# A one-core language-model tower: another order of the opening, projection passes spread over more slots, and one tile instead of two fetched by quads

### Which function is being tuned?

```python
# x: (4, 1024) token ids below 168; table: (168, 512); all weights 512 x 512; 16 heads of 32
def reference(x, table, Wq, Wk, Wv, Wp, weight, bias):
    h = softmax(table, axis=1)[x]                       # (4, 1024, 512)
    n = layernorm(h)
    q, k, v = (split_heads(n @ W.T) for W in (Wq, Wk, Wv))
    scores = q @ k.T / sqrt(32), causal mask
    h = h + merge_heads(softmax(scores) @ v) @ Wp.T
    scale = mean(abs(weight))
    w_t = clip(round(weight / (scale + 1e-10)), -1, 1) * scale
    return h + layernorm(h) @ w_t.T + bias
```

### What does the change do?

The first tile alone is fetched by quads. The projection passes go four to a slot: the 12 passes over three slots in place of two, the 8 passes over two in place of one. One of the four transpose banks becomes a third bank for the projections. In the opening the passes are put in another order: the values are computed before the last quad of scores, into banks of their own; the spreading of the values waits for the values alone, and is read back in three pieces, over three slots; the reach of the values is taken from SBUF, one slot earlier; the reduction over partitions stands ahead of the last quad's fetch; the sums of the feed-forward weight move to later slots.

```diff
-    H_AT = {OL_AT + 1: range(0, 4), OL_AT + 2: range(4, 12)}
-    N_AT = OL_AT + 3
+    H_AT = {OL_AT + 1: range(0, 4), OL_AT + 3: range(4, 8), OL_AT + 4: range(8, 12)}
+    N_AT = OL_AT + 5
...
-    Y_AT = {XL_AT + 2: range(0, 8)}
+    Y_AT = {XL_AT + 2: range(0, 4), XL_AT + 3: range(4, 8)}
...
-    OUT_AT = XL_AT + 3
+    OUT_AT = XL_AT + 4
...
-    NROW, NRING, NWT = 3, 4, 4
+    NROW, NRING, NWT, NTL = 3, 3, 4, 3
...
-    HI_AT, WP_AT, TERN_AT = 7, 9, 16
-    QUAD_TILES = 2
+    WF_AT, HI_AT, WP_AT, TERN_AT = 3, 7, 9, 17
+    QUAD_TILES = 1
...
-        tl = [pb("tl0"), pb("tl1")]
+        tl = [pb(f"tl{i}") for i in range(NTL)]
+
+        score_banks = ring + [tl[2]]
...
             for q in range(QUADS):
+                if q == QUADS - 1:
+                    pool.wait_ge(s_amax, 4)
+                    nc.gpsimd.partition_all_reduce(gmax[:].rearrange("p a b -> p (a b)"),
+                                                   amax[:].rearrange("p a b -> p (a b)"), P, ABSMAX).then_inc(s_gmax, 1)
                 pool.wait_ge(s_quad[q], 16)
                 for t in range(QUAD_TILES):
                     fetch_quad(t, q)
-            pool.wait_ge(s_amax, 3)
-            nc.gpsimd.partition_all_reduce(gmax[:].rearrange("p a b -> p (a b)"), amax[:].rearrange("p a b -> p (a b)"),
-                                           P, ABSMAX).then_inc(s_gmax, 1)
...
-                if n < 2:
-                    keep_v(n)
-                if n == 2:
-                    sum_wf(KC - 1)
+                if n == 0:
+                    keep_scores(3)
+                    keep_v(0)
+                if n == 1:
+                    keep_v(1)
+                if 0 <= n - WF_AT < KC:
+                    sum_wf(n - WF_AT)
...
                 if n == 0:
-                    reach_of_wp()
-                if n == 2:
+                    keep_scores(3)
+                if n == 1:
                     reach_of_v()
                     scale_up()
-                if n == 3:
-                    make_v_blocks()
+                    make_ones()
+                    make_v_blocks(0)
+                if n in (2, 3):
+                    make_v_blocks(n - 1)
+                if n == 4:
                     normalize_probs()
...
+            queries(3)
+            values(0)
+            score_quad(3)
+            values(1)
...
-                pe.wait_ge(s_vt, 4)
-                pe.wait_ge(s_amax, 3)
-                pe.wait_ge(s_ln, 2 * TPB)
+                pe.wait_ge(s_kt, QUADS)
+                pe.wait_ge(s_qt, QUADS)
+                if r == 2:
+                    pe.wait_ge(s_s_dve, 2 * QUADS)
+                for k in range(8 * r, min(8 * r + 8, NB)):
...
+                    pe.wait_ge(s_vt, 2 * (h1 // HQ // 2) + 2)
...
                 if n == LA:
-                    place_values()
-                    for step in range(STEPS):
-                        transpose(0, 1, step)
+                    for r in range(3):
+                        place_values(r)
...
-                    wait(pe, s_out, t - 1)
+                    wait(pe, s_out, t + 1 - NTL)
```

More of the change, by code:

```diff
@@ L358, in keep_scores @@
                     nc.scalar.copy(by_id[:, :, HQ * g + a, :],
-                                   ring[a][0:TH, 0:2 * T].rearrange("p (c t) -> p c t", c=2)).then_inc(s_s_act, 1)
+                                   score_banks[a][0:TH, 0:2 * T].rearrange("p (c t) -> p c t", c=2)).then_inc(s_s_act, 1)
             def sum_wf(c):
@@ L366, in _ @@
             keep_k(0)
[L367 to L374, removed]
+            keep_k(1)
+            keep_scores(0)
+            for e in (6, 7, 8):
+                take_log(e)
+            keep_k(2)
+            keep_scores(1)
+            for e in (9, 10, 11):
+                take_log(e)
+            keep_k(3)
+            keep_scores(2)
+            for e in (12, 13, 14, 15):
+                take_log(e)
             def keep_v(r):
                 act.wait_ge(s_v_ps, r + 1)
-                pair = av[r][:, 0:2 * T].rearrange("p (g t) -> p g t", g=2)
+                pair = tl[r][:, 0:2 * T].rearrange("p (g t) -> p g t", g=2)
                 nc.scalar.copy(v_t[:, 2 * r:2 * r + 2, 0:T], pair).then_inc(s_vt, 1)
@@ L408, in _ @@
                     wait(act, s_h, t - 1)
-                    nc.scalar.copy(o_hi[:, t % 2], tl[t % 2][:].rearrange("p (c i) -> p c i", c=KC)).then_inc(s_ohi, 1)
+                    nc.scalar.copy(o_hi[:, t % 2], tl[t % NTL][:].rearrange("p (c i) -> p c i", c=KC)).then_inc(s_ohi, 1)
                 if (t := tile_at(n, XT_AT)) is not None:
@@ L412, in _ @@
                     wait(act, s_y, t - 1)
-                    nc.scalar.copy(x_hi[:, t % 2], tl[t % 2][:].rearrange("p (c i) -> p c i", c=KC)).then_inc(s_xhi, 1)
+                    nc.scalar.copy(x_hi[:, t % 2], tl[t % NTL][:].rearrange("p (c i) -> p c i", c=KC)).then_inc(s_xhi, 1)
         @block.vector
@@ L454, in _ @@
             nc.vector.tensor_copy(lnt_t[:, 2:4, :], av[1][:, 0:2 * T].rearrange("p (c t) -> p c t", t=T)).then_inc(s_lntt_d, 1)
-            for c in range(3, TPB):
+            for c in range(3, 6):
                 one_hot(c)
@@ L471, in keep_scores @@
                     nc.vector.tensor_copy(by_id[:, :, HQ * g + a, :],
-                                          ring[a][0:TH, 0:2 * T].rearrange("p (c t) -> p c t", c=2)).then_inc(s_s_dve, 1)
+                                          score_banks[a][0:TH, 0:2 * T].rearrange("p (c t) -> p c t", c=2)).then_inc(s_s_dve, 1)
             fixed = {"ops": 0}
@@ L484, in fix, with reach_of_wp @@
                 nc.vector.tensor_tensor(log, log, line, ALU.min).then_inc(s_lcount, 1)
+            def reach_of_wp(half):
+                dve.wait_ge(s_wp, 16)
+                nc.vector.tensor_reduce(amax[:, 0, half:half + 1], wp[:, 2 * half:2 * half + 2, :].rearrange("p c n -> p (c n)"),
+                                        AX.X, ALU.max, apply_absolute_value=True).then_inc(s_amax, 1)
             keep_q(0)
+            one_hot(6)
+            one_hot(7)
             fix(0, 0, 2, 3)
[L488 to L491, removed]
+            keep_scores(0)
+            keep_q(1)
+            reach_of_wp(0)
+            keep_scores(1)
+            keep_q(2)
+            reach_of_wp(1)
+            keep_scores(2)
+            keep_q(3)
             dve.wait_ge(s_ident, 5)
             nc.vector.tensor_scalar(first[:], second[:], -1.0, 1.0, ALU.mult, ALU.add).then_inc(s_one, 1)
[L495 to L498, removed]
             def reach_of_v():
@@ L502, in reach_of_v @@
                     dve.wait_ge(s_vt, 2 * r + 2)
-                    nc.vector.tensor_reduce(amax[:, 1, r:r + 1], av[r][:, 0:2 * T], AX.X, ALU.max,
+                    nc.vector.tensor_reduce(amax[:, 1, r:r + 1], v_t[:, 2 * r:2 * r + 2, 0:T], AX.XY, ALU.max,
                                             apply_absolute_value=True).then_inc(s_amax, 1)
@@ L522, in scale_up, with make_ones @@
                 nc.vector.tensor_scalar(down[:], downs[:], 2.0 ** -26, None, ALU.mult).then_inc(s_down, 1)
-            def make_v_blocks():
+            def make_ones():
                 dve.wait_ge(s_one, 2)
@@ L528, in make_v_blocks @@
                                             ALU.mult).then_inc(s_vblk, 1)
[L529 to L537, removed]
-                    nc.vector.tensor_tensor(
-                        v_blk[:, i0:i2, 0, 0, 0:HD], seen[:, 0:i2 - i0, 0, 0, :],
-                        first[:, i0:i2, 0:1].to_broadcast([P, i2 - i0, HD]), ALU.mult).then_inc(s_vblk, 1)
+            def make_v_blocks(r):
+                bank = (av[0], av[1], tl[2])[r]
+                dve.wait_ge(s_vb_ps, r + 1)
+                i0, i1 = 2 * r, min(2 * r + 2, NB // UB)
+                i2 = min(2 * r + 2, UNITS)
+                seen = bank[:].rearrange("p (i j s d) -> p i j s d", j=UB, s=2, d=HD)
+                for s, mine in enumerate((first, second)):
+                    nc.vector.tensor_tensor(
+                        v_blk[:, i0:i1, 1:UB, s, 0:HD], seen[:, 0:i1 - i0, 1:UB, s, :],
+                        mine[:, i0:i1, 1:UB].unsqueeze(3).to_broadcast([P, i1 - i0, UB - 1, HD]), ALU.mult).then_inc(s_vblk, 1)
+                nc.vector.tensor_tensor(
+                    v_blk[:, i0:i2, 0, 0, 0:HD], seen[:, 0:i2 - i0, 0, 0, :],
+                    first[:, i0:i2, 0:1].to_broadcast([P, i2 - i0, HD]), ALU.mult).then_inc(s_vblk, 1)
             def prepare_wp(c):
@@ L611, in _ @@
                     wait(dve, s_h, t - 1)
-                    nc.vector.tensor_tensor(o_lo[:, t % 2], tl[t % 2][:].rearrange("p (c i) -> p c i", c=KC), o_hi[:, t % 2],
+                    nc.vector.tensor_tensor(o_lo[:, t % 2], tl[t % NTL][:].rearrange("p (c i) -> p c i", c=KC), o_hi[:, t % 2],
                                             ALU.subtract).then_inc(s_olo, 1)
@@ L621, in _ @@
                     wait(dve, s_h2b, t - 1)
-                    nc.vector.scalar_tensor_tensor(out=h2[:, s, :], in0=tl[s][:], scalar=down[:, 0:1],
```

(74 more changed lines are left out.)

### Where does the old version spend its time?

The page is one execution under the profiler, slowest core; times in us unless marked ns, Lnnn a source line. Parts: engine busy times, 40 slices in busy tenths (PEclk is TensorE's granted clock), DMA queues, the critical chain, the costliest instruction groups (busy, mean ns, idle before and its releaser), DMA issues.

```text
span 457.4 us, 10068 instructions
## 1 busy us (share of the span) xinstructions
PE 425.7 (93%) x3223; PEld 361.4 (79%) x3223; DVE 370.7 (81%) x1525; ACT 321.1 (70%) x820; POOL 135.5 (30%) x157
## 2 busy tenths in 40 slices
PE   2981999889999999999999999999999999999984
PEld 1871989768888888888888888888888888888851
DVE  5661486798999999999988888888888888888753
ACT  5482177558877777787877777777777777777720
POOL 3051120232233333333333333333333333332211
PEclk9996575979999999999999999999999999999999
DMA  7787341345444444444444444444444454441101
GB/s 268 286 285 233 122 135 69 115 145 166 165 158 160 153 160 160 160 153 162 155 162 166 164 165 160 166 167 168 168 168 167 168 168 168 168 168 48 45 25 46
DMA packets 16285, 71.28 MB, mean 156 GB/s; under 512 B 1842, under 2 KB 1874, under 8 KB 12226
## 3 DMA queue, kind: packets, MB, share of 16 engines
q0 software_dynamic: 7520, 52.43, 33.5%
q1 hardware_dynamic: 8714, 18.21, 11.4%
HBM read 58.29 MB, written 12.35 MB: 154 GB/s over the span
## 4 chain that ended last, share of the span: by engine, by line
issue 55%; POOL 25%; PE 14%; DVE 2%; ACT 2%; DMA 1%; POOLq 0%; SPq 0%; DVEq 0%
POOL wq L321 9%; POOL wq L286 6%; POOL rows L281 6%; POOL rstd L325 4%; PE av L694 3%; PE av L791 3%; PE tl L816 2%; PE av L750 2%; PE ring L768 2%; DMA tbl<-table 1%; ACT rows L394 1%; PE tl L670 1%; PE ring L718 0%; PE tl L750 0%; PE tl L672 0%
## 5 line engine op out<-in xcount | busy, mean ns | idle before, releaser
L791 PEld LDWEIGHTS av<-v_blk,WT 128*128 128x128 f32 x1408 | 205.0, 198 | 17.1 <-ACT WT L387 1.3
L394 ACT ACTIVATE rows<-rows,nb 128x168 f32<-128x168 f32 x512 | 188.3, 432 | 20.6 <-DVE nb L577 20.3
L791 PE MATMUL av<-v_blk,WT 128*128 128x66 f32 (+1 forms) x1408 | 201.9, 265 | 0.5 <-ACT WT L387 0.4
L816 PE MATMUL tl<-packed,parts 128*128 128x512 f16 x640 | 185.4, 383 | 3.9 <-DVE parts L612 2.5
L577 DVE CUSTOM_DVE_ANT_0 rows<-rows,lcount,neg_one 128x168 f32<-128x168 f32 x512 | 174.2, 387 | 10.2 <-DMA rows<-quad_rows,ids_col 10.2
L387 ACT COPY WT<-ring 128x512 f32<-128x512 f32 x192 | 102.5, 534 | 81.0 <-PE ring L768 78.4
L768 PE MATMUL ring<-ident,rows 128*128 128x128 f32 x672 | 109.0, 281 | 0.6 <-ACT rows L394 0.6
L768 PEld LDWEIGHTS ring<-ident,rows 128*128 128x128 f32 x672 | 85.7, 149 | 14.9 <-ACT rows L394 1.0
L816 PEld LDWEIGHTS tl<-packed,parts 128*128 128x128 f16 x640 | 73.1, 126 | 30.6 <-DVE parts L612 2.8
L321 POOL TENSOR_TENSOR wq<-wv,bias_b 128x512 f32<-128x512 f32 x32 | 43.0, 1344 | 155.8 <-DVE wv L622 146.3
L281 POOL DMA_INDIRECT rows<-score_rows,ids_col x30 | 30.5, 1017 | 105.5 <-PE ring L768 105.0
(11 more groups left out here) (109 smaller groups left out, 238.6 us busy)
## 6 DMA issues: line engine op xcount, KB each, us to landing
out<-wv SPq DMA_DIRECT2D x32, 256.0 KB, 2.0
quad_rows<-by_id SPq DMA_DIRECT2D x4, 441.0 KB
score_rows<-by_id SPq DMA_DIRECT2D x1, 1764.0 KB
wk<-wk_t SPq DMA_DIRECT2D x1, 1024.0 KB, 6.8
wq<-wq_t SPq DMA_DIRECT2D x1, 1024.0 KB, 9.1
wv<-wv_t SPq DMA_DIRECT2D x1, 1024.0 KB, 11.3
wp<-wp_t SPq DMA_DIRECT2D x1, 1024.0 KB, 13.4
wf<-wf_t SPq DMA_DIRECT2D x1, 1024.0 KB, 14.9
```

Source lines behind the costliest of these rows:

```text
L394: ex = nc.scalar.activation(w, w, ACT.Exp, bias=nb[:, n % 4, a:a + 1], scale=-1.0)
L791: mm = nc.tensor.matmul(av[b][:, at:at + V1 * (1 + two)], WT[:, m % NWT, step, :], v_blk[:, k // UB, k % UB, :, :].rearrange("p s d -> p ( ...
L816: mm = nc.tensor.matmul(tl[s][:], a[:, s, c, :], b[:, c, :], start=(i == 0), stop=(i == len(passes) - 1))
```

### How long did it take before?

| | |
|---|---|
| time, median of 3 runs | 463.1 us (462.22 to 463.23) |
| the profiled execution: time, span | 459.18 us, 457.4 us |
| busy over the span | PE 425.7 us (93%), DVE 370.7 (81%), ACT 321.1 (70%), POOL 135.5 (30%) |
| mean granted TensorE clock | 0.951 |
| 40 to 60 us | PE busy 14.99 us, granted clock 0.50; DVE busy 9.35 us |
| 200 to 300 us | PE busy 100.00 us with 796 products, granted clock 1.00; DVE busy 89.40 us |
| 430 to 457 us | PE busy 19.32 us |

### Did it help?

The kernel now needs 5.7% more time.

The changed kernel took 489.53 us (median of 486.08 to 491.26), the kernel before 462.98 us beside it: 1.0567 times as long, interval 1.0506 to 1.0628. The prediction was 443 us.

What follows compares the result with a forecast made beforehand. The prediction took TensorE to bound the middle of the kernel, with VectorE close behind. 11 us from the opening and 9 us credited over the tiles made 463 minus 20, so 443 us, range 430 to 458.

Steps and rivals of the forecast that it cites:

- TensorE is the limit in the middle of the kernel: Mid-kernel: TensorE has full slices at full clock, VectorE close behind (89.40 of 100 us), so TensorE's lost time reaches the end.
- The saving per tile: Five full slots: one projection in each step, 12 steps times 0.045, 0.54 us a tile, about 15 us, 9 credited.
- The opening, 11 us: Kernel start: spreading waits for the values alone, fewer bytes precede the awaited quad, less 1 us taken back; 11 us saved.
- the 8 us: Opening: spreading the values falls into VectorE's wait for the first tile's third quad, some 8 us off the path.
- the 4: Opening: dropping the second tile's quads takes a quarter of the moved bytes ahead of the awaited quad, 4 us more.
- the 1 taken back: Opening: second tile must wait for the whole score table in DRAM, first tile's last quad for the reduction; 1 us lost.
- The way to the other side: Second tile's whole-row fetch starts late, VectorE stalls past 60 us, clock falls, old pace per tile; about 468 us; slower 0.10.

### Why was the prediction wrong?

**The main cause.** The new slots of the projection passes moved VectorE's later work on a tile with them: the statistics of the second layer norm came to stand directly behind a subtraction that waits for TensorE and ScalarE in the same slot, and the normalized input and the output row came behind them. All of it now lies in a loop of waits that closes after one tile: TensorE's attention products up to its turning of the attention output, ScalarE's cast of that, VectorE's subtraction, its further work, its normalization of the first nine heads, and the next tile's first attention product, which waits for that. This loop takes 12.47 us, and so does a tile, where the kernel before took 11.70 at TensorE's pace. The proof is one order of two blocks: with the statistics (1.05 us from their start to the next mask operation) ahead of the subtraction, the changed kernel took 464.4 us in place of 489.5. GpSimd's add of the bias makes one mask operation a tile 1.02 us longer; with the add held back, so that it stalls none, the changed kernel took 488.1 us, and with the statistics moved as well 449.6. Then a tile takes 11.41 us, the loop less the statistics, and TensorE is busy for 99.50 of 100 us where it was 91.97.

**How the loop came about, by the rows.** In the kernel before the same loop exists, but there the slots between the subtraction and the normalization hold only another subtraction. From the timeline of the kernel before:

```profile
411.42 0.69 DVE L612 TENSOR_TENSOR parts<-tl,parts 128x512 f16<-128x512 f32 x1 [0.75 <-ACT parts L409]
...
415.15 0.46 DVE L605 TENSOR_TENSOR wk<-av,rden 128x288 f32<-128x288 f32 x1
...
416.69 0.31 PE L791 MATMUL av<-v_blk,WT 128*128 128x33 f32 x2
...
422.50 0.59 ACT L409 CAST parts<-tl 128x512 f16<-128x512 f32 x1
```

From subtraction to normalization it is 3.73 us (411.42 to 415.15); the attention product starts 1.1 us after the normalization's end, and its slot, not VectorE, decides when. In the changed kernel the same piece takes 4.91 us (451.94 to 456.85), as the statistics, the normalized input and the output row now lie in it; and TensorE's piece, from the attention product to the cast, went from 5.81 us (416.69 to 422.50) to 6.33, since three of its slots hold twelve projection passes in place of eight. With what lies between, 0.62 us from cast to subtraction and 0.61 from normalization to product, the loop was 10.77 us against a tile of 11.70, and became 12.47. A busy share does not show this: VectorE is busy for 90.05 of 100 us after and 88.45 before, and with the add held back for 82.31, at the same 12.47 us a tile.

**TensorE is the limit in the middle of the kernel, so every microsecond that a tile costs it reaches the end.** This is the step that failed. TensorE full at 100.00 of 100 us said that nothing else was longer with the old slots; it did not say how much shorter the next chain was. It was 0.9 us shorter, and the change added 1.7 to it. The prediction counted passes per slot for TensorE and never laid out VectorE's blocks by slot, though the diff moves them with the same constants.

**The saving per tile: one projection beside each pair of attention products, 0.54 us, of which 9 us over 28 tiles were credited.** On TensorE both mechanism and size were about right, but the waits kept most of it from the time. One projection with two attention products does take 0.38 to 0.39 us a step, as summed. With the statistics moved and the add held back a tile fell from 11.70 to 11.41 us, and 0.22 us of that is still a wait ahead of its first attention product, which starts 0.66 us after the transposes before it in place of 0.44. So TensorE's own work is some 11.2 us a tile, 0.5 below 11.70, an estimate from these rows. In time, that kernel's 449.6 us stand against 453.5 with the old slots in the new opening: the new slots gained some 4 us.

**Where the loss lies.** In the changed kernel as it is nothing of that gain showed; from the first to the last add of the bias it took 36 us longer than the kernel before. Settled tiles cost 0.77 us more each, 29 of them 22 us. Another 8 us go with VectorE's repair of the logarithms of the counts, two operations of 0.50 and 0.86 us in every second of the first dozen tiles: six times 1.36. In the kernel before it vanished in spare time (12.5 and 10.9 us a tile by turns, 23.4 for two), in the changed kernel it lies in the loop (13.8 and 12.5). Some 6 us are left. Single tiles of the first dozen are longer still (16.99 us at the most), and there the granted clock falls to half (0.50, 1.2 GHz, from 204 to 207 us) in short stretches. The changed kernel from 200 to 250 us (busy time and number of PE, PEld, DVE, ACT, POOL; then the mean granted clock):

```profile
200.00:250.00 50.00, 43.79 (x328) 39.38 (x329) 42.51 (x166) 33.26 (x87) 14.03 (x15) 0.93 0.45 150
```

The kernel before has 1.00 there. Whether the clock makes those 6 us was not tried.

**The opening, 11 us: the spreading of the values falls into the wait for the quad, and fewer bytes stand ahead of that quad.** About right. With the projection passes put back into their old slots and the new opening kept, the kernel took 453.46 us, 1.9% below the kernel before (interval 1.2 to 2.6%), some 9 us. How these divide into the 8 us, the 4 and the 1 taken back was not tried. Fetching the second tile as whole rows cost VectorE one wait of 3.80 us, to 54.17 us, earlier than that tile's first mask operation in the kernel before (58.17 us).

**The way to the other side: a late second tile, VectorE at its old pace, 468 us.** The side was right and the mechanism wrong. The second tile was not late, and VectorE fell behind its old pace by its place in the loop, not by its load: with GpSimd's add moved in the kernel before, so that it stalls one mask operation a tile there too, VectorE was busy for 96.10 of 100 us and a tile stayed at 11.70.

**A tempting cause that was not the one.** GpSimd's add of the bias makes one mask operation a tile 1.02 us longer, 28 us in all, very near the measured loss. Yet with the add held back alone the changed kernel still took 488.1 us: the time went into VectorE's wait for the cast, from 0.50 to 1.51 us. The stall counted only after the statistics had been moved, 464.4 us with it and 449.6 without: the subtraction then had no wait left to take it up.

### What carries over to other kernels?

Before work is spread over other slots, lay out every engine's blocks by slot, mark where two engines wait for each other within a tile, and add up each loop that closes after one tile; the longest of engine loads and loops is the pace, and a busy share shows only the loads. Inside a slot, put work that needs nothing ahead of an operation that waits for another engine. A long operation whose extra time equals the loss is not yet its cause: ask whether a wait stands right behind it, and take it away alone.

### What did the runs show of the hardware?

VectorE's mask operation, which reads two tensors from SBUF, took 1.40 us in place of 0.38 when it came up 0.13 us after GpSimd's 1.34 us add of two tensors had begun, and ended 0.2 us after the add (449.71 and 449.58 us); one that was already running went on, and the statistics, which read one tensor, kept their 0.69 us beside such an add in the kernel before (417.98 and 417.84 us). The Trainium skill, "SBUF — State Buffer", section "Who interferes with whom", says that VectorE and GpSimd share a pair of ports under an exclusive lock, and that a VectorE instruction with two inputs in SBUF contends with a GpSimd instruction that reads SBUF, while one with a single such input does not. The rows agree: 1.02 us of delay for one operation that reads two, and none for the statistics.
